# The last expert tile's rows added to the token sums by a one-hot matmul instead of an accumulating scatter

**Profiler page.** How to read it: one execution, slowest core, us unless ns; L and a number is a source line. 1 busy time by engine, 2 the same in 40 slices (tenths; PEclk the granted TensorE clock), 3 DMA queues, 4 the chain that set the end, 5 groups by cost and what they waited for, 6 DMA issues and landing times. The chain is left out here.

```text
span 673.7 us, 14735 instructions
## 1 busy us (share of the span) xinstructions
PE 561.5 (83%) x4972; PEld 387.2 (57%) x4972; DVE 476.8 (71%) x921; ACT 406.5 (60%) x979; POOL 262.9 (39%) x292
## 2 busy tenths in 40 slices
PE   5637677799899899899899899989669877999970
PEld 4526345567566567566566566655554644666640
DVE  1985558888888888888888888877668849533333
ACT  2576457487587587587587587565437728534431
POOL 3431034354354354354354354344415822333331
PEclk9975689999999999999999999999857979999995
DMA  8926201311200200200200200401327777333324
GB/s 242 277 70 192 58 18 32 76 32 34 76 32 31 74 31 31 74 31 31 74 31 31 74 31 31 139 32 61 98 70 246 250 213 208 57 63 57 49 32 117
DMA packets 55330, 57.36 MB, mean 85 GB/s; under 512 B 17286, under 2 KB 44238, under 8 KB 55054
## 3 DMA queue, kind: packets, MB, share of 16 engines
q1 hardware_dynamic: 50910, 50.89, 25.3%
q0 software_dynamic: 4384, 5.99, 5.3%
HBM read 46.74 MB, written 10.13 MB: 84 GB/s over the span
## 5 line engine op out<-in xcount | busy, mean ns | idle before, releaser
L728 POOL TENSOR_TENSOR c_rcp<-c_sum,neg_one 112x2 f32<-112x2 f32 x64 | 44.6, 696 | 191.5 <-ACT probs L882 191.5
L732 POOL TENSOR_TENSOR probs<-probs,c_rcp 112x750 f32<-112x750 f32 x64 | 91.8, 1434 | 5.0
L882 ACT ACTIVATE probs<-ps_s,c_neg 112x375 f32<-112x375 f32 x128 | 72.6, 578 | 26.7 <-DVE c_neg L1128 26.6
L766 ACT ACTIVATE kt_hi<-ps_o 128x376 fp32r<-128x376 f32 x64 | 31.8, 497 | 60.3 <-PE ps_o L159 60.3
L1822 POOL DMA_INDIRECT moe_sum<-gsh_hi,xs_in x21 | 33.2, 1583 | 78.7 <-ACT gsh_hi L1870 62.8
L1132 DVE SCALAR_TENSOR_TENSOR cpt_lo<-ps_t,cpt_hi 125x672 f16<-125x672 f32 x64 | 54.3, 849 | 11.7 <-ACT cpt_hi L889 11.7
L1128 DVE TENSOR_REDUCE c_neg<-ps_s 112x2 f32<-112x750 f32 x64 | 59.4, 929 | 1.3 <-PE ps_s L159 1.3
L2102 PE MATMUL ps_h<-w_ex,xst_hi 128*128 (+1 forms) x168 | 58.5, 390 | 0.9 <-DVE xst_lo L1911 0.9
L1507 PE MATMUL ps_t<-ident,probs 112*128 112x112 f32 x384 | 48.3, 262 | 7.6 <-DVE cpt_lo L1132 7.1
L157 PE MATMUL ps_o<-ctxt_hi,w_k_lo 128*128 128x376 f16 x128 | 42.3, 330 | 12.2 <-DVE oct_lo L1141 11.0
L1507 PEld LDWEIGHTS ps_t<-ident,probs 112*128 112x128 f32 x384 | 40.5, 141 | 17.2 <-issue 9.0
(11 more groups left out here) (337 smaller groups left out, 1755.6 us busy)
## 6 DMA issues: line engine op xcount, KB each, us to landing
chunk<-in_L_ffn_ew_dram SPq DMA_DIRECT2D x24, 512.0 KB, 3.5
spare<-in_L_ffn_ew_dram SPq DMA_DIRECT2D x18, 512.0 KB, 6.2
store<-in_L_ffn_ew_dram SPq DMA_DIRECT2D x6, 512.0 KB, 6.0
ctx_raw<-in_ctx_dram SPq DMA_DIRECT2D x8, 375.0 KB
moe_in<-chunk SPq DMA_DIRECT2D x1, 2709.0 KB, 13.8
plain_raw<-in_L_xattn_w_kv_dram SPq DMA_DIRECT2D x2, 1024.0 KB, 17.1
xs_in<-moe_in SPq DMA_DIRECT2D x15, 129.0 KB, 2.0
ctx_all<-in_ctx_dram SPq DMA_DIRECT2D x1, 1800.0 KB, 22.7
```

Source lines behind the costliest of these rows:

```text
L728: pool.tensor_tensor(c_rcp[:, s % 2, :], c_sum[:, s % 2, :], neg_one[:, :], ALU.pow).then_inc(sg["c_rcp_ready"], 1)
L732: pool.tensor_tensor(p, p, r, ALU.mult).then_inc(sg["p_normed"], 1)
L882: act.activation(probs[:, s % 2, h, 0:SK], ps_s[0:N, h, 0:SK], ACT.Exp, bias=c_neg[:, s % 2, h:h + 1], accum_out=c_sum[:, s % 2, h:h + 1]) ...
```

**Starting point.**

| what | before |
|---|---|
| time, median of 3 runs | 675.41 us |
| the profiled execution's own time | 675.51 us |
| its span in the profile | 673.7 us |
| PE busy | 561.5 us (83%) |
| DVE busy | 476.8 us (71%) |
| ACT busy | 406.5 us (60%) |
| POOL busy | 262.9 us (39%) |
| 21 accumulating scatters, busy on POOL | 33.2 us |

**Computes.**

```python
B, N, D = 8, 112, 256          # x is [B, N, D]; 896 tokens
def swiglu(x, w1, w2, w3):
    h = x @ w1
    return h * jax.nn.sigmoid(h) * (x @ w2) @ w3
gate_out = x @ gate_w                          # 8 experts
top_v, top_i = jax.lax.top_k(gate_out, 2)
w = softmax over the two chosen, 0 elsewhere
out = jax.vmap(one_expert, in_axes=(0, 0, 0, 2))(ew1, ew2, ew3, w).sum(0)   # one_expert: swiglu * w
out = out + swiglu(x, sw1, sw2, sw3)           # shared expert
x = _layernorm(x + out, axis=-1)
```

**Modification.** The first 20 tiles are scattered as before, and `moe_sum` is read back when the 20th has landed. GpSimd writes the numbers 0 to 895 into every partition (`token_no`), and VectorE compares them with the token number of each row of the last tile; `hot` is that matrix of zeros and ones, 128 x 896 in f32. TensorE multiplies `hot` with the last tile's `y_sb`, eight products of 112 tokens into four PSUM banks, and then adds each `res[:, b, :]` by a product with the identity into the same place. The layer norm reads the sums from PSUM (`total(b)`) instead of from `res`.

```diff
--- before.py
+++ after.py
@@ -1655,6 +1655,8 @@
         w_ex = sb("w_ex", [P, EXP * WE], F16)
         spare = sb("spare", [P, 2, 3 * WK])
         raw = [store[:, :, :].rearrange("p b c -> p (b c)")[:, 0:3 * WK], spare[:, 0, :], spare[:, 1, :]]
+        token_no = spare[:, 0, 0:TOK]
+        hot = spare[:, 0, TOK:2 * TOK]
         rows = w_ex[0:N, (EXP - 2) * WE:].bitcast(F32)[:, 0:2 * B * XW].rearrange("p (c b d) -> p c b d", c=2, b=B)
         y_out = store[0:N, :, :].rearrange("p b c -> p (b c)")[:, 0:B * D].rearrange("p (b d) -> p b d", b=B)
 
@@ -1702,6 +1704,7 @@
         stats = sb("ffn_stats", [N, B, 6])
         mv = sb("ffn_mv", [N, B, 2])
         rstd = sb("ffn_rstd", [N, B])
+        last_token = sb("last_token", [P, 1])
         var = sb("ffn_var", [N, B])
         shift = sb("ffn_shift", [N, B])
         neg_half = sb("ffn_neg_half", [N, B])
@@ -1714,6 +1717,9 @@
         ps_logits = ps_g[0:N, 1, 0:B * EXP]
         ps_count = ps_x[0:N, 0:EXP]
         ps_rank = ps_x[0:N, P:P + B * EXP]
+
+        def total(b):
+            return ps_h[0:N, b // 2, (b % 2) * D:(b % 2) * D + D]
 
         def ps_shared(b):
             return (ps_y, ps_g[:, 0, :])[b % 2][0:N, 0:D]
@@ -1767,7 +1773,7 @@
             for t in range(TB, TILES):
                 load_tile(t)
             for hf in range(2):
-                sp.wait_ge(sg["added"], 16 * TILES)
+                sp.wait_ge(sg["added"], 16 * (TILES - 1))
                 h = slice(4 * hf, 4 * hf + 4)
                 sp.dma_start(res[:, h, :], acc[0:TOK, :].rearrange("(b n) d -> n b d", n=N)[:, h, :]).then_inc(sg[f"summed{hf}"], 16)
             for i in range(4):
@@ -1815,7 +1821,10 @@
                 pool.dma_start(xs_in[:, t, :], xs[t * P:(t + 1) * P, :]).then_inc(sg[f"xs_first{t}"], 16)
 
             pool.wait_ge(sg["sums_started"], 32)
-            for t in range(TILES):
+            for t in range(TILES - 1):
+                if t == EXP:
+                    pool.wait_ge(sg["w_lo"], 3 * (EXP + 1))
+                    count_up(token_no, [[1, TOK]]).then_inc(sg["token_no"], 1)
                 pool.wait_ge(sg["y_ready"], t + 1)
                 if t >= 1:
                     pool.wait_ge(sg["added"], 16 * t)
@@ -1902,7 +1911,7 @@
                 for b in range(4 * hf + 2, 4 * hf + 4):
 
                     act.wait_ge(sg["y_shift"], hf + 1)
-                    act.activation(y_out[:, b, :], res[:, b, :], ACT.Identity, bias=shift[:, b:b + 1],
+                    act.activation(y_out[:, b, :], total(b), ACT.Identity, bias=shift[:, b:b + 1],
                                    scale=rstd[:, b:b + 1]).then_inc(sg["out_ready_act"], 1)
 
         @block.vector
@@ -2026,6 +2035,15 @@
             def g_lo(t):
                 dve.wait_ge(sg["gt_hi"], t + 1)
                 dve.tensor_tensor(gt[1][:, t % 2, :], ps_g[:, t % 2, :], gt[0][:, t % 2, :], ALU.subtract).then_inc(sg["gt_lo"], 1)
+
+            def last_rows(t):
+                if t == TILES - 2:
+                    dve.wait_ge(sg["xt_full"], TILES)
+                    dve.tensor_copy(last_token[:, :], xs_in[:, (TILES - 1) % TB, D + 1:D + 2].bitcast(U32)).then_inc(sg["last_token"], 1)
+                else:
+                    dve.wait_ge(sg["last_token"], 1)
+                    dve.wait_ge(sg["token_no"], 1)
+                    dve.tensor_scalar(hot, token_no, last_token[:, 0:1], None, ALU.is_equal).then_inc(sg["hot"], 1)
 
             for i in range(KD):
                 x2t_lo(i)
@@ -2061,12 +2079,14 @@
                 g_lo(t)
                 if t + 2 < TILES:
                     x_lo(t + 2)
+                else:
+                    last_rows(t)
                 for piece in pieces[1:]:
                     convert(*piece)
 
             def moments(b):
-                dve.wait_ge(sg[f"summed{b // 4}"], 16)
-                dve.bn_stats(stats[:, b, :], res[:, b, :]).then_inc(sg["y_stats"], 1)
+                dve.wait_ge(sg["total"], b // 2 + 1)
+                dve.bn_stats(stats[:, b, :], total(b)).then_inc(sg["y_stats"], 1)
 
             def aggregate(b):
                 dve.wait_ge(sg["y_stats"], b + 1)
@@ -2083,7 +2103,7 @@
                 dve.scalar_tensor_tensor(shift[:, h], mv[:, h, 0], -1.0, rstd[:, h], op0=ALU.mult, op1=ALU.mult)\
                     .then_inc(sg["y_shift"], 1)
                 for b in range(4 * hf, 4 * hf + 2):
-                    dve.tensor_scalar(y_out[:, b, :], res[:, b, :], mv[:, b, 0:1], rstd[:, b:b + 1], ALU.subtract, ALU.mult)\
+                    dve.tensor_scalar(y_out[:, b, :], total(b), mv[:, b, 0:1], rstd[:, b:b + 1], ALU.subtract, ALU.mult)\
                         .then_inc(sg["out_ready"], 1)
             for hf in range(2):
                 for b in range(4 * hf, 4 * hf + 4):
@@ -2233,6 +2253,17 @@
                 if t + 1 < TILES:
                     up(t + 1, at[t + 1], 1)
                 down(t, at[t])
+            pe.wait_ge(sg["hot"], 1)
+            pe.wait_ge(sg["y_ready"], TILES)
+            pe.wait_ge(sg["g_ready"], unit_of(TILES))
+            for b in range(B):
+                pe.matmul(total(b), hot[:, b * N:(b + 1) * N], y_sb[:, (TILES - 1) % 3, :], start=b % 2 == 0, stop=False)
+            for b in range(B):
+                if b % 4 == 0:
+                    pe.wait_ge(sg[f"summed{b // 4}"], 16)
+                last = pe.matmul(total(b), ident[0:N, 0:N], res[:, b, :], start=False, stop=b % 2 == 1)
+                if b % 2:
+                    last.then_inc(sg["total"], 1)
 
 
 def decoder_layer(nc, A, out):
```

**Forecast.** The prediction took a serial chain of transfers, each accumulating scatter landing before the next is issued, as the bound. Its terms, -4.4 + 1.2 = -3.2 us, gave 672.2 us, with a range of 671.0 to 674.4 us.

**Effect.** The edit hardly moved the run time (-0.39%).

In eight runs of each, taken together, the changed kernel takes 673.0 us (median, 672.22 to 674.81) and the kernel before 676.03 us (673.8 to 677.13). The ratio is 0.9961, with a 95% interval of 0.9946 to 0.9976: 2.6 us, 0.4%, faster. The two medians by themselves lie 3.0 us apart; gains and losses between kernels are told by the ratios unless a trace is named. The prediction was 672.2 us with a range of 671.0 to 674.4 us.

The account below looks back on a forecast made before the run.

Parts of the forecast that it names:

- Taking out the last scatter: In the serial chain before the read-back: the read-back starts at about 655.6 and lands at about 659.75, 4.4 us earlier.
- Building the matrix of zeros and ones on VectorE and counting on GpSimd: Ahead of the new products: the comparison, under 1 us on VectorE, and the GpSimd counting fall into idle time.
- The first set: Eight products with the last tile's rows: 3.4 us from 654.24, ending at 657.7, hidden behind the read-back.
- An f32 product of 256 columns: Price of each new TensorE product: 0.43 us, assuming a true f32 product needs twice the passes of a transpose.
- Some 0.2 us of latency: After the read-back's landing at 659.75: an allowance of some 0.2 us on top of the identity products' 3.4 us.
- The clock: TensorE between its two sets of products: idle only about 2 us, so full speed (2.4 GHz) was expected.
- the set at half speed: Strongest opposing case: the identity products take 6.9 us and, with somewhat slower PSUM reads, the kernel ends at 675.8 us.
- What the products give back: After the read-back's landing: eight identity products, then two statistics, end 4.4 us after it instead of 3.2, losing 1.2 us.
- The sum of 3.2 us: Whole kernel: 4.4 us gained before the read-back less 1.2 us given back after it, so 3.2 us faster.

**Why the prediction was right.**

By the measured ratio the gain is 2.6 us against 3.2 us forecast, and the time of 673.0 us lies inside the forecast range of 671.0 to 674.4 us. The main cause of the outcome: one accumulating scatter with its landing is gone from a serial chain in which nothing else could run. In the kernel before, 4.42 us pass from the landing of the 20th scatter (655.59) to the start of the read-back (660.01); after, 0.01 us. With this removal alone the kernel took 671.3 us where the kernel before took 676.24 us beside it, a gain of 4.5 us by the ratio of 0.9934. The changed kernel keeps less of it mainly because the products with the identity come after the read-back: with these left out, it took 671.83 us, also a ratio of 0.9934. The end of the two profiled executions, from the start of ScalarE's copy of the 20th of 21 tiles' rows and cut at the same events, in microseconds:

| stretch | before | after | difference |
|---|---|---|---|
| copy of the 20th tile's rows to the landing of its scatter | 4.75 | 4.67 | -0.08 |
| to the start of the read-back | 4.42 | 0.01 | -4.41 |
| read-back until it has landed | 4.15 | 3.88 | -0.27 |
| to the end of the last statistics | 3.22 | 4.63 | +1.41 |
| to the end of the span | 6.32 | 6.79 | +0.47 |
| sum | 22.86 | 19.98 | -2.88 |

- Taking out the last scatter was forecast to shorten the chain by 4.4 us. It did: 4.41 us in the trace, and with the scatter put back the last landing came 4.53 us after the one before it and the kernel took 680.76 us, a ratio of 1.0063 to the kernel before.
- Building the matrix of zeros and ones on VectorE and counting on GpSimd were forecast to fall into idle time. The comparison took 0.70 us and was done 0.9 us before the last tile's rows were ready; with the counting, the stretch from the first scatter to the 20th tile's copy took 91.6 us, as before.
- The first set, with the matrix of zeros and ones, was forecast to be hidden behind the read-back. It was, by 1.47 us. It also did something that the forecast used without pricing it: it kept TensorE busy. With the first set left out the kernel took 676.28 us against 676.24 us for the kernel before, so the whole gain was gone, because the clock fell to half (1.2 GHz) in the 6.20 us of idle time and the products with the identity took 5.84 us in place of 3.71 us.
- An f32 product of 256 columns was assumed at 0.43 us, by twice the rate of a transpose. Eight took 3.71 us, 0.46 us each. Some 0.2 us of latency were allowed between the landing and the first product; the trace has 0.04 us.
- The clock was forecast to stay at full speed across an idle time of about 2 us. TensorE was idle for 1.51 us and the granted clock stayed at 1.00. The forecast gave 6.9 us for the set at half speed, with the kernel ending at 675.8 us, 0.4 us slower than before. The set was priced too high: the clock returned within it, and it took 5.8 us both with the first set left out and with the scatter put back. With the first set left out the kernel came out level with the kernel before all the same.
- What the products give back was forecast as 1.2 us (3.4, 0.2 and 0.7 us make 4.3, not the 4.4 us it used, so its own terms give 1.1 us) and measured as 1.41 us. The size was nearly right, but the path behind it was not. The forecast let the chain run through all eight products and then two statistics. The trace has only the first four products in it: the first four statistics end 2.83 us after the landing in place of 1.43 us, and these 1.40 us are nearly the whole loss. VectorE then needs the aggregation and four more statistics, 664.10 to 665.51, as it did before. The last product ends at 664.63, before the last pair of statistics needs it. That the two paths come out nearly alike is luck: all eight products and two statistics, at their measured 3.71 and 0.7 us, would end only 0.2 us earlier.
- Not in the sum at all: +0.47 us between the last statistics and the end. Of this, 0.27 us is the normalisation. The first of the four stores waits for VectorE's first two normalisations, which take 0.99 us from PSUM in place of 0.73 us from SBUF (start us, us, engine, line, operation; the first two rows are of the kernel before, the others of the changed one):

```profile
667.84 0.73 DVE L2086 TENSOR_SCALAR store<-ffn_res,ffn_mv,ffn_rstd 112x256 f32<-112x256 f32 x2
668.60 2.22 SPq L1778 DMA_DIRECT2D out_dram<-store  x4
...
665.98 0.99 DVE L2106 TENSOR_SCALAR store<-ps_h,ffn_mv,ffn_rstd 112x256 f32<-112x256 f32 x2
...
667.00 2.06 SPq L1784 DMA_DIRECT2D out_dram<-store  x4
```

  So the first store starts 1.49 us after the last statistics, where it was 1.22 us. The other kernels go the same way: 1.21 us with the removal alone, which reads SBUF, and 1.47 to 1.48 us in the three that read PSUM (scatter put back, first set left out, second set left out). The Trainium skill ("VectorE: DVE Perf Modes", section "Why PSUM operands drop a tier") says that an f32 operand in PSUM holds VectorE to its basic rate, and this pair of numbers agrees in direction. The other 0.20 us lie between the start of the first store and the end of the span, 5.30 us against 5.10 us; the four other kernels have 5.14 to 5.28 us there, and no run isolates it.
- The read-back's -0.27 us wasn't forecast either. It took 4.15 and 4.21 us in the two kernels whose layer norm reads SBUF and 3.83 to 3.92 us in the four whose layer norm reads PSUM; what makes this difference no run shows.

The sum of 3.2 us came within 0.3 us of the traced 2.88 us partly by luck: the unforecast 0.47 us at the end was offset by the unforecast 0.27 us of the read-back.

**What to carry to other kernels.**

Where accumulating transfers have to follow each other, the last one costs the time from the landing before it to its own start and then its time to landing, here 0.73 and 3.67 us, for 128 rows of 256 values. The products that replace it should be split by what they wait for: what is known early goes ahead of the read-back and is hidden, and only the rest stands behind it, cut so that its first part releases the next engine. And before counting idle TensorE time as free, look at the granted clock: work that fills the wait can pay for itself. Without the first set this kernel was 2.2 us slower.

Could the wait between the scatters be dropped instead? The Trainium skill ("DMA: Bandwidth & Descriptors", section "Rules for kernel authors") says of an accumulating DMA beside another access to the same bytes to wait for the earlier one's semaphore, as an update can be lost otherwise. No run here tried it; what the trace shows is the price of waiting, 3.87 and 3.67 us to landing for the last two scatters.

**What the runs showed of the hardware.**

- Removing eight matmuls made the kernel 2.2 us slower. In the trace 2.15 of 2.39 us lie where the remaining products ran at the lower clock. That the clock would return in the middle was not expected: TensorE worked again from 661.23 us, and the granted clock was 0.50 until 665, 0.69 in 665:666 and 1.00 in 666:667. With the scatter put back, the products began at 666.31 us, and the clock was 0.50 until 670, 0.68 in 670:671 and 1.00 in 671:672.
- The statistics instruction reads f32 from PSUM as fast as from SBUF (1.42 and 1.40 us for four of 112x256), while the normalisation in the same place takes a third longer from PSUM (0.99 and 0.73 us for two). ScalarE's part of the normalisation is slightly shorter from PSUM (1.02 and 1.09 us for two). In this kernel, what an operand in PSUM costs depends on the engine and the instruction.
